# Macaron layer: seven unread products on TensorE in place of twelve, and new instruction orders on all engines

**Profiler page.** One profiled execution on the slowest core, in us unless ns is written; L12 is line 12 of the kernel. 1 busy time (PEld: TensorE's weight loads), 2 busy tenths in 40 slices (PEclk: granted clock), 3 DMA queues, 4 the chain that ended last, 5 costly groups with the idle time before them and its releaser, 6 DMA issues.

```text
span 647.7 us, 21027 instructions
## 1 busy us (share of the span) xinstructions
PE 634.1 (98%) x7870; PEld 419.4 (65%) x7870; DVE 593.5 (92%) x1655; ACT 562.2 (87%) x1108; POOL 498.2 (77%) x617
## 2 busy tenths in 40 slices
PE   6799999999999999999999999999999999999997
PEld 5466665666676566667657666756666676666666
DVE  4998799999999999999999999999999998888887
ACT  5989997999999799999889999998999996566554
POOL 3254785899899779799968988986799997665545
PEclk9999999999999999999999999999999999999999
DMA  7900000487789278796746777973698874200000
GB/s 202 285 2 2 3 1 2 84 146 133 129 123 169 42 124 140 126 136 120 128 70 122 140 137 127 148 132 63 107 137 147 140 138 78 50 18 2 18 1 18
DMA packets 226489, 62.97 MB, mean 97 GB/s; under 512 B 213202, under 2 KB 225620, under 8 KB 226388
## 3 DMA queue, kind: packets, MB, share of 16 engines
q1 hardware_dynamic: 226388, 61.64, 53.4%
HBM read 7.87 MB, written 1.05 MB: 14 GB/s over the span
## 4 chain that ended last, share of the span: by engine, by line
PE 88%; DVE 6%; issue 2%; ACT 2%; DMA 0%; POOL 0%; SPq 0%; DVEq 0%; POOLq 0%; ACTq 0%
PE bank L1164 25%; PE bank L1166 24%; PE bank L1165 24%; PE bank L1344 8%; PE bank L1307 5%; DVE probs L1842 2%; DVE glu L1750 1%; DVE xs L1781 1%; PE bank L1172 1%; DVE glu L1755 1%; PE bank L1208 1%; DMA bias_b<-in_L_ffn_routing_bias 0%; ACT gluh L1511 0%; ACT glu L1487 0%; POOL glul L1127 0%
## 5 line engine op out<-in xcount | busy, mean ns | idle before, releaser
L1127 POOL TENSOR_TENSOR glul<-glu,gluh 128x512 f16<-128x512 f32 x191 | 218.9, 1162 | 78.4 <-ACT gluh L1511 77.9
L1131 POOL TENSOR_TENSOR paired<-probs,paired 128x512 f16<-128x512 f32 x160 | 184.2, 1163 | 22.5 <-ACT paired L1536 21.6
L1490 ACT ACTIVATE glu<-bank,tanh_scale 128x512 f32<-128x512 f32 x167 | 112.4, 680 | 37.9 <-PE bank L1166 34.4
L1528 ACT ACTIVATE probs<-probs,exp_bias 128x128 f32<-128x128 f32 (+3 forms) x256 | 129.1, 552 | 4.2 <-POOL exp_bias L1139 4.1
L1842 DVE CUSTOM_DVE_ANT_0 probs<-bank,causal,score_scale 128x128 f32<-128x128 f32 (+3 forms) x256 | 126.2, 545 | 3.6 <-POOL paired L1131 2.9
L1164 PE MATMUL bank<-w3h,gluh 128*128 128x128 f16 x708 | 125.3, 219 | 0.1
L1166 PE MATMUL bank<-w3h,glul 128*128 128x128 f16 x708 | 125.1, 219 | 0.0
L1165 PE MATMUL bank<-w3l,gluh 128*128 128x128 f16 x708 | 125.1, 219 | 0.0
L1750 DVE SCALAR_TENSOR_TENSOR glu<-glu,bank 128x512 f32<-128x512 f32 x167 | 113.5, 679 | 9.6 <-ACT glu L1490 9.0
L1511 ACT ACTIVATE gluh<-glu 128x512 f16<-128x512 f32 x191 | 113.4, 623 | 9.6 <-DVE glu L1755 8.8
L1755 DVE SCALAR_TENSOR_TENSOR glu<-glu,bank 128x512 f32<-128x512 f32 x167 | 114.7, 687 | 5.8
(11 more groups left out here) (247 smaller groups left out, 1613.4 us busy)
## 6 DMA issues: line engine op xcount, KB each, us to landing
pT<-paired SPq DMA_TRANSPOSE x160, 3.3
attention_raw<-in_L_attn_W_qkv SPq DMA_DIRECT2D x6, 256.0 KB, 5.2
xs<-in_L_attn_inputs SPq DMA_DIRECT2D x4, 256.0 KB, 4.1
vh<-in_L_ffn_W SPq DMA_DIRECT2D x6, 128.0 KB
pT<-in_L_ffn_W SPq DMA_DIRECT2D x6, 128.0 KB
out<-xs SPq DMA_DIRECT2D x3, 256.0 KB, 2.8
raw_more<-in_L_ffn_W SPq DMA_DIRECT2D x4, 128.0 KB
attention_raw<-in_L_attn_W_out SPq DMA_DIRECT2D x2, 256.0 KB, 6.2
```

Source lines behind the costliest of these rows:

```text
L1127: pool.tensor_tensor(glul[pair][:, :], g[:, :], gluh[pair][:, :], ALU.subtract).then_inc(glu_low)
L1131: pool.tensor_tensor(paired[n % PAIRED][:, 1, :], probs[n % PROBS][:, :], paired[n % PAIRED][:, 0, :], ALU.subtract).then_inc(probs_low)
L1490: act.activation(g[:, :], psum[b1.bank][:, :], ACT.Tanh, scale=tanh_scale[:, j:j + 1]).then_inc(tanh_made)
L1528: e = act.activation(pr[:, at:at + (qt + 1) * P], pr[:, at:at + (qt + 1) * P], ACT.Exp, bias=exp_bias[:, gp % 2, qt, head:head + 1], scale ...
```

**Old kernel.**

| | before |
|---|---|
| median of 3 runs | 649.8 us (649.66 to 649.97) |
| profiled execution, its own time | 649.4 us |
| span in its profile | 647.7 us |
| TensorE busy | 634.1 us (98%) |
| VectorE busy | 593.5 us (92%) |
| ScalarE busy | 562.2 us (87%) |
| GpSimd busy | 498.2 us (77%) |
| chain that ended last, share of TensorE | 88% |

**Computes.**

```python
def _swiglu(u, w1, w2, w3):
    h = jnp.einsum('...d,hd->...h', u, w1)
    v = jnp.einsum('...d,hd->...h', u, w2)
    return jnp.einsum('...h,dh->...d', jax.nn.sigmoid(h) * h * v, w3)

# ffn: E = 8 experts, K = 4 of them kept, hidden width 341, and one shared expert (Ws1, Ws2, Ws3)
gate = jnp.einsum('bsd,ed->bse', x, Wg) + routing_bias
_, top_idx = jax.lax.top_k(gate, K)
mask = jax.nn.one_hot(top_idx, E, dtype=gate.dtype).sum(-2)
weights = softmax(where(mask > 0, gate, -inf)) * mask
out = _swiglu(x, Ws1, Ws2, Ws3)
h1 = jnp.einsum('bsd,ehd->ebsh', x, W1)
h2 = jnp.einsum('bsd,ehd->ebsh', x, W2)
eo = jnp.einsum('ebsh,edh->ebsd', jax.nn.sigmoid(h1) * h1 * h2, W3)
out = out + jnp.einsum('ebsd,bse->bsd', eo, weights)

# the layer
x = x + 0.5 * ffn(layernorm(x))
x = x + attention(layernorm(x), W_qkv, W_out)
x = x + 0.5 * ffn(layernorm(x))
```

**Change tried.** Seven steps `F` are made in place of twelve. The four strings of `ORDER` are new: the same steps of each engine, five `F` fewer on TensorE, in another order almost everywhere. On TensorE the strings begin as shown: eleven `F`, two transposes of weights and `z` before; two `F`, `z`, the two transposes and five `F` after, with `G` ahead of the first `N` in place of behind it, and `S` ahead of three further `T` in place of behind them. On ScalarE `l` and `B` change places, and `C` now follows `z`. The four stores that VectorE issues (`DDDD`) stand 94 of its steps earlier.

```diff
 NATIVE = 2
-WARMING = 12
+WARMING = 7
...
 ORDER = {
     "gpsimd": (
-        "LLnLLLLssssfELssELLsssEssssnssssssEWssWWWsssWWssssnWWsssfsssssbspYbbppnbppsppbbssppybssppubpbsppsbpp"
...
+        "nLLLLLLsfELLLssssssEsssEssEssnsssssWWWssfWssssWssnWWsssWssssssbsspbpYbpnbppppbbsssppbyppubbssppsbppp"
...
     "tensor": (
-        "BFFFFFFFFFFFTTzFNTGTTSgNhhTGSTTTTThTddhhdhhGddShTTTddTdhhddTTdGhhShddTTTddTdhRhTdTXhhdzTdThhdTddghdh"
-        "hhddhddddhhdhhhhddxhhzxdddkhvvhddvvhhqkhdqqvdxhqxkdhqwqhvddwhwwqkhwwddqqhwwvdhwqkwhdxqqvwwgxwhdhdwwq"
...
-        "dwhhhhhxhxodhdhhdddhhddhhxhxddddhhgddhhhdxhhxddhddhdhhhhhddhxhxddhdhdhhhdddhxhxhdddhhhdhddhdxHxddddd"
+        "BFFzTTFFFFFGNSgTTTNhhGTTSTTTThTdhdhdhhGddTShdTTTddhhTdThddGThShTTTddddhhdRdTThXdhzTdhddTTghddhhhdhhh"
+        "hddddhddhhddxhhhzxdddkvhhvvddvhhqkhdqqvhdxqxkhddqqwwhwvhdwqkhwddwqqhwwhvdqkwwhdxqqxwgvwhdwhdwwqkhwwd"
...
+        "hxhxddhdohddhhhhhddxhxhdhddhdgdhhdhdhxhxhddhdddhhhhddxhxdhdhhhhddddhhdxhhxddhdddhhhdhhdxHxddddd"
     ),
     "scalar": (
-        "lBCzNMMMPPPPNPMshrhsPPPhsPPPPhsshMMhhsMhPPPssAAhAsPhssPhAshhAAAssPPPAPAhhsPlPhhsssQzPPPhZhssPWWhsWhh"
...
+        "BlzCMMMNPPPPPNMhrhsPPsPhPPPPssshhMMhhsMhPPPAsssshhPAssPAAhhAAhAPAPPPsAshshAPPlhsszPhhZsQsPWshWPPshhWh"
...
     "vector": (
-        "nlMMzGSgPPPPUOOrhPGjShPPUhPPPPPhhMMMchGhSUhPPPMMMMchPcPhGhShhUnPPPchRPPhXhhPcPzhPPchQgrPhchhjhchhhhc"
...
+        "nlMMGzSgPPPPUPOOrGhSjhPPPhUPPPPhhMMMcGhhSUhPPPcMMMhhMPPcGhhShPUPPcnhPRPhXhPczhhPPgchcPPhhhrjhQhhhccn"
...
```

More of the change, by code:

```diff
@@ L702 @@
-        "sssssssfssssssssssssssssssssssH"
+        "nLLLLLLsfELLLssssssEsssEssEssnsssssWWWssfWssssWssnWWsssWssssssbsspbpYbpnbppppbbsssppbyppubbssppsbppp"
+        "bssbupppssbppupbbfppbsspppbupbssbsspppbnbuppsppbsypubbpsppspnssusssybpubsbpppbssppbpsbspppbspbpubpss"
+        "sppbupbssbpppbfpspubsbppsspbppbubpspsbpnpppubbspsbspppbyusbppsssnppssussbyupbsppbbssppsspbpbfsppbupp"
+        "bpbspppbsspubpbppsbsppubbpsppbssppbupbpsssbpppnbpbussppbypspbubppssnppuysssssbspsbubpppbssppbpbpsspb"
+        "uppssbbsppppbspbfubspppsbpubpsbppssbppnubppspbssbppupsbypbpspbppsbbuspsspppsssssususssssfsnssyssssss"
@@ L703 @@
+        "sssssssssfssssssssssssssssssssH"
     ),
     "tensor": (
-        "BFFFFFFFFFFFTTzFNTGTTSgNhhTGSTTTTThTddhhdhhGddShTTTddTdhhddTTdGhhShddTTTddTdhRhTdTXhhdzTdThhdTddghdh"
-        "hhddhddddhhdhhhhddxhhzxdddkhvvhddvvhhqkhdqqvdxhqxkdhqwqhvddwhwwqkhwwddqqhwwvdhwqkwhdxqqvwwgxwhdhdwwq"
-        "khdwwdqqhwqdwkhwwqwqhddwqhkhwwwxqxwqdhhwwdoqwdhwdqqhwwhdwhwhdhwhdxwwkvvvwwhvxqdkhqqhvdhdddqkohwqqhwv"
-        "whdwqwkhdwqqxgwwvxhdwdwqkdhdwwwqqhvwhdqkwhwddwwqqhhwxqwkhxdwwqqhhwwddqkwhwddwqqhwwowqhddqqhwhwxwwxhh"
@@ L709 @@
-        "whdddhwwwkvhvvvddwhwkqdhqqvhdxqxkhowgdhwqwqvdhwdqkwdhdwwqqhvwhdwwqkhwdwqqhvwhwwxqxkhwdqqdwhdwwqwkhhw"
-        "dqqdwhdwwqkhwwdqqhwwxohqxwwhwddqqwhdhdwhwdhdwwhhwwkvvhwwvvqkdghxqxdqdhdvhdqkhowdqqhwvwhqwdwkdhwxqqvw"
-        "hhwwwxqkhddwqqvwhwwdqkwdhwdqqwwhhdqkwhwwdxqxdwwqhhwkqhdwwddqqdhwwhowwqhwdqqhhwwdhwxgwxdwhhdhdhdwddww"
-        "dwhhhhhxhxodhdhhdddhhddhhxhxddddhhgddhhhdxhhxddhddhdhhhhhddhxhxddhdhdhhhdddhxhxhdddhhhdhddhdxHxddddd"
+        "BFFzTTFFFFFGNSgTTTNhhGTTSTTTThTdhdhdhhGddTShdTTTddhhTdThddGThShTTTddddhhdRdTThXdhzTdhddTTghddhhhdhhh"
@@ new lines @@
+        "hddddhddhhddxhhhzxdddkvhhvvddvhhqkhdqqvhdxqxkhddqqwwhwvhdwqkhwddwqqhwwhvdqkwwhdxqqxwgvwhdwhdwwqkhwwd"
+        "qqhdwwqwkhdqwwqhddwqhkwhwwxqxdqwhhwwdowqhdwdqqdwhhwwwhdhwhhdwwkvvvwwhxqxvdkhqqdhvhdddqkohwwqqhwvhdww"
+        "qkhdwqqxgvwwhxdwwqdkhwddwwqqhvhdwwqkhwddwwqqhhwwxqxkhwdqqwwhdhdqwkddhwwwqqhwoqwwhddwqqwhhxhwhxwwhddh"
+        "wwddwkvvvhvdwwhkqdhqqvhdxqxkhogdhwwwqqvdhwddwqkhwwdqqhwvdhqwwkhdwwqqhvwhwwxqxkhdwwqqdwhdqwwkhhdwqqwd"
+        "hwqdwkhwwdqqhwwxohqxwdhwwdqqwhhdwwhdhdwwhhdwwkvvhwvwvdqkgxqxdhdqvhhddqdkhwoqqhwwvhwwqkddhwxqqwvhhwxq"
@@ L713 @@
+        "wwkhdwwqqvhwwdqdwkhwddqqhwwhwdqwkdhwxqxwdqwhhkwwqhddddwwqqwhhowwqhwdqqhwdhhxwwwxgwdhhddhdhwwdddwwhhh"
+        "hxhxddhdohddhhhhhddxhxhdhddhdgdhhdhdhxhxhddhdddhhhhddxhxdhdhhhhddddhhdxhhxddhdddhhhdhhdxHxddddd"
     ),
     "scalar": (
-        "lBCzNMMMPPPPNPMshrhsPPPhsPPPPhsshMMhhsMhPPPssAAhAsPhssPhAshhAAAssPPPAPAhhsPlPhhsssQzPPPhZhssPWWhsWhh"
-        "WsssrhhWWhhssshsWWhhhsslhzhssskhvvhsvvhhsssskhepesveppheepkpsheepphlveehppyskhseepepusshpevhpepkehpe"
-        "puessspvrephephsepkhepusephepepekphseepuheppsshsepkhseeppseeuhphlpeypespheeupshseppheephhspuhssshksv"
@@ L718 @@
[L718 to L722, removed]
@@ L723 @@
-        "sshsssshshhhssslyhshhhssshhsrshhhssshhssshshhhhhhsssssshhhsshhshhshssshhhshshshsssshsHMM"
+        "BlzCMMMNPPPPPNMhrhsPPsPhPPPPssshhMMhhsMhPPPAsssshhPAssPAAhhAAhPAPPPsAshshAPPlhsszPhhZsQsPWshWPPshhWh"
+        "rhWshhshsssWshsWWhhlhsshhWzsskvhhvsvvhshsssskhepesphevpeepkhpeepsplhysvehpepkhepepeussphehvspepekhpe"
+        "pssuepervehphspespkhepeupshsepepkhepeepphssuephskshepeeppespuhheeplpephsyueeppshsheepphhepuhssshkvvs"
+        "vhsslyvkhepeuhspvhepepekssephspesphepvheeppkhepuepeprsvhesseppkhueeppsshevpheeppksehpuepsshehpeepssk"
@@ new lines @@
+        "hpepusephehpeepkpeephsuplshepepsehupepyephshephhsssephephslkvsvvhyuvsshkuheesppshvespkhepepesshrpeps"
+        "vehpeeppukheepssphevehppsepkheepssuphvehpepsekphepeusspheeppekhehpeppussephsepkhepesphepuselheppeyph"
+        "sseepushpephhepephushhlyksvvhssvvsskueprsheevhhppeesppskhseeppshepvepehkupehpsespsvhehpepepkshepeusv"
+        "pheeppeskhpueesppshehpeeskppeehppuslehshpskeephpeuspepyhhsespeepphusepehhphssesepeprhphusshsshhhshsu"
+        "sshshhsshshhhhslssyhhhhssssshhhshssrhhhsshhsssshhshhssshhsshhhssshshhshsshhhhsshhssssHMM"
@@ L731 @@
-        "hmmhihhigrjhhcchcihihhhhhhcanhhcchhhhhchchhcgrjhhhhDDDDhchhchhchhhhcchhhhhhchchchhhhhchHccclllllllll"
+        "nlMMGzSgPPPPUPOOrGhSjhPPPhUPPPPhhMMMcGhhSUhPPPcMMMhhMPPcGhhShPUPPcnhPRPhXhPczhhPPgchcPPhhhrjhQhhhccn"
+        "hhhhhczhckvhhvvcvhhmkhmmnvhmckhmmihvchmkhimmichvhmikhmmgrjvihchmikhmmchimkhimchmihmkhinmmhhicniamhcm"
+        "mhchiihhhihkvvvihcmkhvmmcvhhmkcahmmhivhimkhmmgrjvchimikhcmmhvhimikchmmhiihmkhcmmihhmnkcihmmichmiahmm"
+        "hhnhhciichhikvvvhcvihmkhmmvhcmkhagrjhmmvhiimckhmmhvichmkhimmhvhimcikhmmchiimkhhmmcihmkhimnhmnihamchi"
@@ L732 @@
+        "mmhichhichhihkvvhivvmkgrjmhcmvhchmckhammihvimhkhmmvhhicmiDDDDkhmmvhciimkhmcmhhmiiknhmcimhhimkhcmmhhc"
+        "iiamhmmhhhiigrjhchchciihhhhhhhccanhhhchhhchhhchchhhgrjhhcchhchhhhhchhchhhchhhchcchhhhhhHccclllllllll"
         "ll"
```

**Outcome.** Run time stayed within half a per cent, down by 0.35%.

| | before | after |
|---|---|---|
| median, timed together (5 runs each) | 649.97 us (649.66 to 650.21) | 647.37 us (647.14 to 647.87) |
| ratio, 95% interval | | 0.9965 [0.9954, 0.9976] |
| profiled execution, its own time | 649.4 us | 647.87 us |
| span in its profile | 647.7 us | 646.1 us |
| TensorE busy | 634.1 us (98%) | 633.3 us (98%) |

The change makes the kernel 2.6 us faster by the medians and 2.3 us (0.35%) by the ratio. In a second series it took 647.78 against 649.77 us, ratio 0.9963 [0.9949, 0.9976].

The account below looks back on a forecast made before the run. The prediction took TensorE to bound the kernel through its body. It put the start at -0.3 us and the body at zero, give or take 1 us, and predicted 649.5 us, between 647.9 and 651.2.

Parts of the forecast that it names:

- the scales come 1.0 us sooner: First 20 us: the first scale's spread, at 14.12, follows the hidden product directly at about 13.1; weighed about 55 to 45.
- they come 0.4 us later: First 20 us, rival: 20 records at slow 0.215 us end at about 12.2, spread at about 14.5; weighed 45 against 55.
- What is left to win lies in the first 20 us: Start of the kernel: the only stretch where the new order was expected to gain, put at -0.3 us.
- the body at zero: Kernel body: TensorE busy 519.06 of 520 us from 60 to 580 us, so no change, give or take 1 us.

**Why the prediction was wrong, and where the time came from.**

The prediction said 649.5 us, within 647.9 and 651.2; the kernel takes 647.37, 2.6 us less than before. The main cause: the new order between 20 and 60 us takes away TensorE's two waits for the spreads of scales, 2.6 us together, and alone made the kernel 1.8 us faster. The new order behind 60 us is worth 2 us behind the new first 60 us, and the change as a whole needs it.

**The start: seen rightly, weighed too kindly.** The prediction named two courses for the first 20 us: the scales come 1.0 us sooner, or TensorE, left idle between its second unread product and the turning of the input, goes on at its slow pace and they come 0.4 us later. (Weighed 55 to 45 these give -0.37 us, not -0.3.) The second is what happened in the profile of the kernel after: the ten records of unread products ended at 12.2 us, as the prediction had worked out, and the spread of the first scale came at 14.99 us in place of 14.12. It was 0.9 in place of 0.4 us, as the fp32 hidden product behind still ran partly slow (2.67 against 1.95 us). The size changes with the execution: in three other profiles with this start the spread came at 15.03, 14.70 and 13.78 us. With the new order for the first 20 us alone the kernel took 651.35 us, 1.2 us more than before. With seven unread products in the old order it took 0.8 us more. In the whole change the number of unread products made no measured difference: with five more it took 647.61 us. So the smaller number of unread products gives nothing; the orders do.

The Trainium skill says in "TensorE: Matmul & The Clock Gate", under "What's actually happening", that "the default state is throttled, and activity releases the throttle." The traces agree that the start is slow: the first unread records stood 0.21 us apart in every kernel, later ones 0.11 us. When the pace rose differed. With eleven unread products in front, all in the old order, it rose at 8.0 to 10.2 us in four profiles. With twelve in the new order, seven of them ahead of the turning of the input, it rose at 8.3 us. With seven in the new order, where TensorE stood 2.1 us behind the second, it rose at 11.5, 13.3, 14.0 and 14.0 us. With seven in the old order, where it was at work from 4.6 to 10.1 us without a gap, it rose at 14.0 us too, in the slowest of its eleven executions. So these profiles show the slow pace lasting longer with seven than with twelve unread products; they do not show that the idle stretch is the reason.

**The step that failed: "What is left to win lies in the first 20 us", and the body at zero.** This was read off one busy share, 519.06 of 520 us from 60 to 580 us, and the stretch between, 20 to 60 us, was never looked at. There TensorE in the kernel before was busy 37.10 of 40 us. Its waits held 2.6 us for VectorE's `spread`, 1.9 ahead of the second scale and 0.7 ahead of the third. VectorE was late for both: the gathered maxima of the second scale were ready to be reduced at about 21.7 us, and VectorE did a hidden product's step and a weight split first and came to them at 23.02; the third spread took 1.17 us in place of 0.22, beside a product of GpSimd. In the new order the gather's step stands ahead of them, and TensorE has transposes between gather and spread. TensorE is busy 38.97 of 40 us there. That stretch alone in the new order made the kernel 1.8 us faster (648.03 against 650.17 us, ratio 0.9972 [0.9963, 0.9981]).

**The same step, its second half: the rest is not neutral.** The order behind 60 us was set at zero. Alone it is near that (650.00 against 650.17 us). But with the new order up to 60 us and the old one behind, nothing is left of the gain: 649.86 against 649.77 us, while the whole change takes 647.78 beside it. By the time at which TensorE has streamed a given number of columns, both are 1.2 to 1.3 us ahead of before at 66 us. The old order then lets the lead fall to 0.6 us at 420 us by small delays, two of them of 0.35 us, where TensorE stood for GpSimd's `glul` at 97.6 us and for VectorE's `glu` at 255.7 us, and to nothing behind 430 us, where a transpose by DMA lands late. The new order widens it to 1.6. So the main cause of the measured 2.6 us is a pair: the waits for two scales between 20 and 60 us are gone, and the order of the rest adds to what was won. The old rest does not lose the gain in every case: with the old start in front, the new order of 20 to 60 us kept its 1.8 us with the old rest behind. With the new start in front nothing was left. There the two stretches alone would add up to +1.2 - 1.8 = -0.6 us, and 0.1 us was measured, with an interval of 0.6 us either way, so this may be little more than the sum. What goes beyond the sum is the new rest: 0.2 to 0.5 us alone, at most 1.0, and 2.1 to 2.3 us behind the new first 60 us.

The busy share of 99.8% could not show this: TensorE's records overlap and their ends are modelled. Of the delay of 0.35 us at 97.6 us, counted from start to start, the profile shows 0.18 us as idle. And the kernel after, which gains between 60 and 580 us, is busy there 518.63 us in place of 519.06.

**What stays open.** The profiled executions are 1.5 us apart, the medians 2.0 to 2.6, as the one of before lies 0.6 us under its median and the one of after 0.5 us above. What sets executions of one kernel apart is not settled. Two things are seen: the moment at which TensorE's pace rises, and late transposes. The latter showed in four of six profiles with the old order behind 60 us and in none of four with the new one; the 27 runs of before in one series reach up to 652.3 us, the ten of the kernel after 647.9. Ten profiles are too few to show it, and no run moved the transposes alone. Which of the many moves behind 60 us give the 2 us was not tried either, nor the old start with both new stretches behind it, which would tell whether the new start costs anything in the whole. Moving the two gathers of VectorE alone gave 0.5 us (ratio 0.9991 [0.9982, 1.0000]), as the transposes behind the second spread then waited 0.9 us for a bank that ScalarE had not read; so the two gathers alone do not make the 1.8 us.

**What to carry to other kernels.**

Read the busy time of the limiting engine by stretch and sum its waits by releaser before putting any stretch at zero; here 2.6 us stood in two lines of the waits. In a kernel with fixed orders what a stretch is worth depends on the stretches around it (here the order behind 60 us gave at most 1.0 us alone and 2.1 us behind the new first 60 us): test the stretch alone and test it with the rest. Fewer unread products at the start left TensorE slow for longer (to 11.5 to 14.0 us in place of 8.0 to 10.2 us), and a faster start was spent again where the next scale or bank was not ready. Look at more than one execution before reading a moment of the start: with one and the same order it moved by 2.5 us.

**What the runs showed of the hardware.**

A 10 by 10 product of VectorE seems to have waited for GpSimd. Kernel before, timeline at 36 us:

```profile
36.01 1.16 POOL L1127 TENSOR_TENSOR glul<-glu,gluh 128x512 f16<-128x512 f32 x1 [1.57 <-ACT gluh L1511]
36.02 1.17 DVE L1591 TENSOR_SCALAR spread<-ident,greatest_of 10x10 f32<-10x10 f32 x1
```

With VectorE doing two of its steps, the gathers of the second and third scale, earlier, timeline at 22 us:

```profile
21.88 1.26 POOL L1127 TENSOR_TENSOR glul<-glu,gluh 128x512 f16<-128x512 f32 x1 [13.32 <-ACT gluh L1511]
...
22.50 0.27 DVE L1583 TENSOR_REDUCE greatest_of<-bank 10x1 f32<-10x128 f32 x1
22.80 0.36 DVE L1591 TENSOR_SCALAR spread<-ident,greatest_of 10x10 f32<-10x10 f32 x1
```

Elsewhere the same instruction took 0.22 us. Both times it ended within 0.03 us of the end of GpSimd's product, so it looks held until that product was done. The reduction just ahead of it was not: it took 0.27 us beside GpSimd's product and 0.27 us in the kernel before, where GpSimd was idle. In three further kernels with the old order there the 10 by 10 product took 1.17 to 1.18 us. The Trainium skill, "GPSIMD Engine Reference", in the table under "1. Specifications", has GpSimd's SBUF interfaces shared with VectorE, with contention for instructions of VectorE in a 2-port mode or with two SBUF inputs. The traces agree that there is contention, with about 0.95 us for one small instruction; no run shows which of the two kinds this instruction is.

TensorE's slow pace does not show in the clock column of these profiles: it reads 1.00 from 0 to 20 us, where the records of the same fp32 product stood 0.21 us apart at first and 0.11 us later.
